# LoRA's first product taken from X operands that the layer's own products hold in SBUF, and products 6 and 7 of layer 0 swapped

## The diff under test

h is taken from the X operands of the products, which stand split in SBUF, in two halves per sample: for the first sample of a pair with the operands of P1 and P2, for the second with those of Q5 (whose X is a difference of two quarters, so that A's two halves are summed for the second half of h) and of the other sample's quarter, now in Q4. The first half is copied out of PSUM by ScalarE; the second is made in the same bank, 16 matmuls again, and VectorE adds the copy. The number of matmuls stays. P7 and Q4 change places. P2, Q4 and P7 begin their PSUM banks afresh where P2 and Q4 added onto what stood there (P7 did already), and VectorE adds the earlier sum while it reads them, at P2 in place of ScalarE; after P7 it adds the bank to the last quarter as well. Two quarters of the result now end with P7. GpSimd's accumulating loads of B belong to Q4 still, and so come before P7's plain ones.

```diff
-    P1, P2, Q5, P6, Q3, P7, Q4 = range(7)
+    P1, P2, Q5, P6, Q3, Q4, P7 = range(7)
+    FORMED = (Q5, P6, Q3, P7)
     ORDER = ((0, 0), (0, 1), (1, 1), (1, 0))
-    UNITS = 36
-    FIRST = (0, 8, 12, 20, 24, 28, 32)
-    WINDOW = (0, 3, 6, 7)
-    HPOS = (1, 2, 4, 5)
+    UNITS = 28
+    Y11, Y21, Y22, Y12 = range(4)
+    ENDS = (P2, Q3, P7, P7)
 ...
-        return j * UNITS + FIRST[p] + (WINDOW[q] if p in (P1, Q5) else q)
-    def h_unit(sample, g):
-        return (sample // 2) * UNITS + FIRST[Q5 if sample % 2 else P1] + HPOS[g]
+        return j * UNITS + 4 * p + q
+    def h_before(b, half):
+        j = b // 2
+        return (unit(j, Q5, 2), unit(j, Q4, 1))[half] if b % 2 else (unit(j, P1, 2), unit(j, P2, 1))[half]
+    def h_product(b, half):
+        return 7 * (b // 2) + ((Q5, Q4) if b % 2 else (P1, P2))[half]
+    h_at = {h_before(b, half): (b, half) for b in range(NB) for half in range(2)}
 ...
-    B_OF = {P2: 0, Q3: 2, P7: 4, Q4: 6}
+        return 8 * (pp // 7) + 2 * FORMED.index(pp % 7) + g + 1
+    B_OF = {P2: 0, Q3: 2, Q4: 4, P7: 6}
 ...
-        return unit(j, (P2, Q3, P7, Q4)[i // 2], 1 if i % 2 == 0 else 3)
+        return unit(j, (P2, Q3, Q4, P7)[i // 2], 1 if i % 2 == 0 else 3)
 ...
-        return j == 0 and p in (Q5, P6, P7, Q4)
+        return j == 0 and p in (Q5, P6, Q4, P7)
 ...
-    def part_step(j, p):
-        return unit(j, p, 3) + (9 if p == P2 or (p == Q4 and j < NP - 1) else 5)
+    def part_step(j, quarter):
+        if j == NP - 1:
+            return unit(j, ENDS[quarter], 3) + (5, 5, 4, 6)[quarter]
+        return unit(j, ENDS[quarter], 3) + (5, 5, 5, 9)[quarter]
 ...
+        behind = sb("behind", [P, 2 * S + CW + KT * RANK], F32)
+        h_half = [behind[:, b * S:(b + 1) * S] for b in range(2)]
 ...
-                    if j == 1 and p in (Q5, P6, P7, Q4):
+                    if j == 1 and p in (Q5, P6, Q4, P7):
                         wait_saved(sp, unit(0, p, q))
-                    load_raw(place_of["w", n], (a11, a12, w0_made[0, v], w0_made[1, v], a22, w0_made[2, v],
-                                                w0_made[3, v])[p])
+                    load_raw(place_of["w", n], (a11, a12, w0_made[0, v], w0_made[1, v], a22, w0_made[3, v],
+                                                w0_made[2, v])[p])
                     return
                 if p in (P6, Q4):
                     wait_saved(sp, unit(0, Q5 if p == P6 else P6, q))
-                load_raw(place_of["w", n], (a11, a12, a11, w0_made[0, v], a22, a21, w0_made[1, v])[p])
+                load_raw(place_of["w", n], (a11, a12, a11, w0_made[0, v], a22, w0_made[1, v], a21)[p])
                 if summed(j, p):
-                    load_raw(place_of["+", n], (None, None, a21, a22, None, a22, a12)[p])
+                    load_raw(place_of["+", n], (None, None, a21, a22, None, a12, a22)[p])
 ...
-            def hi_a(b, g):
-                hu = 4 * b + g
+            def hi_a(b, half):
                 act.wait_ge(a_loaded, 16 * (b + 1))
-                if hu >= 2:
-                    act.wait_ge(w_used, h_unit((hu - 2) // 4, (hu - 2) % 4) + 1)
-                nc.scalar.copy(a_rep[hu % 2][:, :, :, 0:RANK],
-                               a_in[:, g * UK:(g + 1) * UK, :].unsqueeze(2).broadcast_to([P, UK, REP, RANK])
-                               ).then_inc(a_hi_done, 1)
+                if b % 2 and half:
+                    act.wait_ge(a_summed, b // 2 + 1)
+                if 2 * b + half >= 1:
+                    act.wait_ge(h_half_summed, 2 * b + half)
+                for g in range(2):
+                    k = (0 if b % 2 else 2 * half) + g
+                    nc.scalar.copy(a_rep[g][:, :, :, 0:RANK],
+                                   a_in[:, k * UK:(k + 1) * UK, :].unsqueeze(2).broadcast_to([P, UK, REP, RANK])
+                                   ).then_inc(a_hi_done, 1)
+            def copy_h(b):
+                act.wait_ge(h_half_summed, 2 * b + 1)
+                if b >= 2:
+                    act.wait_ge(w_used, b_last(8 * (b // 2 - 1) + (7 if b % 2 else 3)) + 1)
+                nc.scalar.copy(h_half[b % 2], h_ps).then_inc(h_half_copied, 1)
             def hi_h(b):
-                act.wait_ge(w_used, h_unit(b, NG - 1) + 1)
+                act.wait_ge(h_added, b + 1)
                 nc.scalar.copy(h_rows[b % 2][:, :], h_ps).then_inc(h_hi_done, 1)
             def hi_b(t):
                 act.wait_ge(b_loaded, 16 * (t + 1))
-                if t % 8 >= 6:
-                    act.wait_ge(b_added, 16 * (2 * (t // 8) + t % 8 - 5))
+                if t % 8 in (4, 5):
+                    act.wait_ge(b_added, 16 * (2 * (t // 8) + t % 8 - 3))
                 if t >= 2:
                     act.wait_ge(w_used, b_last(t - 2) + 1)
-                if t % 8 in (4, 5):
+                if t % 8 in (6, 7):
                     nc.scalar.mul(b_rows[t % 2][:, :], b_in[:, :], -1.0).then_inc(b_hi_done, 1)
 ...
+                if n - 2 in h_at:
+                    b, half = h_at[n - 2]
+                    if half == 0:
+                        copy_h(b)
+                    else:
+                        hi_h(b)
 ...
-                if n - 2 in h_at and h_at[n - 2][1] == 3:
-                    hi_h(h_at[n - 2][0])
 ...
-            def lo_a(b, g):
-                hu = 4 * b + g
-                dve.wait_ge(a_hi_done, hu + 1)
-                nc.vector.tensor_tensor(a_rep[hu % 2][:, :, :, RANK:2 * RANK],
-                                        a_in[:, g * UK:(g + 1) * UK, :].unsqueeze(2).broadcast_to([P, UK, REP, RANK]),
-                                        a_rep[hu % 2][:, :, :, 0:RANK].bitcast(F32), ALU.subtract).then_inc(a_lo_done, 1)
+            def lo_a(b, half):
+                if b % 2 and half:
+                    dve.wait_ge(a_lo_done, 4 * b + 2)
+                    nc.vector.tensor_tensor(a_in[:, 0:2 * UK, :], a_in[:, 0:2 * UK, :], a_in[:, 2 * UK:4 * UK, :], ALU.add
+                                            ).then_inc(a_summed, 1)
+                for g in range(2):
+                    k = (0 if b % 2 else 2 * half) + g
+                    dve.wait_ge(a_hi_done, 4 * b + 2 * half + g + 1)
+                    nc.vector.tensor_tensor(a_rep[g][:, :, :, RANK:2 * RANK],
+                                            a_in[:, k * UK:(k + 1) * UK, :].unsqueeze(2).broadcast_to([P, UK, REP, RANK]),
+                                            a_rep[g][:, :, :, 0:RANK].bitcast(F32), ALU.subtract).then_inc(a_lo_done, 1)
+            def add_h(b):
+                dve.wait_ge(h_half_summed, 2 * b + 2)
+                dve.wait_ge(h_half_copied, b + 1)
+                nc.vector.tensor_tensor(h_ps, h_ps, h_half[b % 2], ALU.add).then_inc(h_added, 1)
 ...
                     k = 4 * c + m
                     bank = in_halves(ps[2 * c + m // 2][:, m % 2:m % 2 + 1, :])
-                    if p == Q3:
+                    if p == P2:
+                        dve.wait_ge(t1_copied, 4 * j + 2 * c + m // 2 + 1)
+                        nc.vector.scalar_tensor_tensor(rows_of(u, c, m), bank, bias[:, k:k + 1], rows_of(t1, c, m),
+                                                       ALU.add, ALU.add).then_inc(y11_made, 1)
+                    elif p == Q3:
                         nc.vector.scalar_tensor_tensor(rows_of(t1, c, m), bank, bias[:, 8 + k:9 + k], rows_of(t1, c, m),
                                                        ALU.add, ALU.subtract).then_inc(y21_made, 1)
-                    elif p == P7:
+                    elif p == Q4:
                         if m == 0:
                             dve.wait_ge(v5_less_u, 2 * j + c + 1)
+                        nc.vector.scalar_tensor_tensor(rows_of(v5, c, m), bank, bias[:, k:k + 1], rows_of(v5, c, m),
+                                                       ALU.add, ALU.add).then_inc(v5_plus_q4, 1)
+                    else:
                         nc.vector.scalar_tensor_tensor(rows_of(u, c, m), rows_of(u, c, m), bias[:, 8 + k:9 + k], bank,
                                                        ALU.add, ALU.subtract).then_inc(y22_made, 1)
-                    else:
-                        nc.vector.scalar_tensor_tensor(rows_of(v5, c, m), bank, bias[:, k:k + 1], rows_of(v5, c, m),
-                                                       ALU.add, ALU.add).then_inc(y12_made, 1)
 ...
+                if n - 2 in h_at and h_at[n - 2][1] == 1:
+                    add_h(h_at[n - 2][0])
+                    lo_h(h_at[n - 2][0])
 ...
-            def multiply_h(n):
-                b, g = h_at[n]
-                pe.wait_ge(w_hi_done, n + 1)
-                pe.wait_ge(w_lo_done, n + 1)
-                pe.wait_ge(a_hi_done, 4 * b + g + 1)
-                pe.wait_ge(a_lo_done, 4 * b + g + 1)
-                if g == 0:
-                    if b % 2 == 1:
-                        pe.wait_ge(y11_made, 8 * (b // 2) + 8)
-                    elif b > 0:
-                        pe.wait_ge(y12_made, 8 * (b // 2))
```

(141 more changed lines are left out.)

39 lines of the change are left out of this document (14 added, 25 removed).

## The program it belongs to

```python
def layer0(x, ids, W, bias, A, B):            # W 2048 x 2048, shared
    h = einsum('bsd,brd->bsr', x, A[ids])     # LoRA's first product
    return einsum('bsd,od->bso', x, W) + bias + einsum('bsr,bor->bso', h, B[ids])
x = x + layer0(x, itok_B_6_15, base_weight, base_bias, lora_A_w, lora_B_w)
x = x + einsum('bsi,boi->bso', x, weight[itok_B_3_7])   # layer 1
```

## Where the time went without the edit

| | before |
|---|---|
| time, median of 3 runs | 2610.51 us (2609.57 to 2612.61) |
| time of the profiled execution | 2609.1 us |
| its span | 2607.4 us |
| before the first matmul | 8.1 us |
| granted TensorE clock, mean | 0.994 |
| TensorE busy | 2541.3 us (97%), 11136 matmuls |
| VectorE busy | 1684.7 us (65%) |
| ScalarE busy | 1044.9 us (40%) |
| DMA | 634.13 MB, mean 243 GB/s |

### Its profile

One profiled execution on the slowest core, in us unless ns is written; L12 is line 12 of the kernel. 1 busy time (PEld: TensorE's weight loads), 2 busy tenths in 40 slices (PEclk: granted clock), 3 DMA queues, 4 the chain that ended last, 5 costly groups with the idle time before them and its releaser, 6 DMA issues.

```text
span 2607.4 us, 26771 instructions
## 1 busy us (share of the span) xinstructions
PE 2541.3 (97%) x11136; PEld 2096.0 (80%) x11136; DVE 1684.7 (65%) x942; ACT 1044.9 (40%) x687; POOL 139.6 (5%) x117
## 2 busy tenths in 40 slices
PE   8989989999999999999999999999999999999999
PEld 6767867788878888788888888888888888888887
DVE  5457565465654665555657777767767776776774
ACT  5313134422244322443224354454535445454542
POOL 0000000000000000000000100101010000101000
PEclk9999999999999999999999999999999999999999
DMA  8587896557765566655577886959678595967854
GB/s 315 194 296 287 298 356 265 205 197 250 245 238 195 209 231 238 234 203 219 205 251 258 259 289 182 350 162 299 233 225 292 179 351 164 290 238 224 297 174 133
DMA packets 138875, 634.13 MB, mean 243 GB/s; under 512 B 13956, under 2 KB 31492, under 8 KB 82692
## 3 DMA queue, kind: packets, MB, share of 16 engines
q1 hardware_dynamic: 112624, 571.58, 59.9%
q0 software_dynamic: 23680, 44.05, 9.6%
q10 hardware_dynamic: 2452, 16.79, 1.6%
HBM read 523.31 MB, written 109.05 MB: 243 GB/s over the span
## 4 chain that ended last, share of the span: by engine, by line
PE 85%; DMA 7%; DVE 3%; ACT 3%; issue 1%; SPq 1%; POOL 0%; ACTq 0%; DVEq 0%; POOLq 0%
PE ps L1257 15%; PE ps L1259 15%; PE ps L1260 15%; PE ps L1165 13%; PE ps L1167 13%; PE ps L1166 13%; DMA raw<-in_base_units 2%; ACT w_hi L698 2%; DMA w_made<-raw 1%; DMA raw<-in_x_units 1%; DMA k_raw<-in_weight_units 1%; PE ps L1175 1%; DVE w_lo L891 1%; DMA b_in<-in_lora_b_rows 1%; DVE xa L910 1%
## 5 line engine op out<-in xcount | busy, mean ns | idle before, releaser
L1165 PE MATMUL ps<-x_hi,w_hi 128*128 128x512 f32 x1776 | 696.4, 392 | 51.2 <-DVE x_lo L915 20.9
L1257 PE MATMUL ps<-w_hi,yc_hi 128*128 128x512 f32 x1792 | 697.3, 389 | 0.5 <-DVE c L1083 0.5
L1260 PE MATMUL ps<-w_hi,yc_lo 128*128 128x512 f32 x1792 | 697.1, 389 | 0.0
L1259 PE MATMUL ps<-w_lo,yc_hi 128*128 128x512 f32 x1792 | 697.1, 389 | 0.0
L1166 PE MATMUL ps<-x_lo,w_hi 128*128 128x512 f32 x1776 | 694.2, 391 | 0.0
L1167 PE MATMUL ps<-x_hi,w_lo 128*128 128x512 f32 x1776 | 694.0, 391 | 0.0
L891 DVE TENSOR_TENSOR w_lo<-raw,w_hi 128x2048 fp32r<-128x2048 f32 x143 | 328.6, 2302 | 333.6 <-ACT w_hi L698 333.0
L698 ACT CAST w_hi<-raw 128x2048 fp32r<-128x2048 f32 x143 | 272.5, 1911 | 526.6 <-PE ps L1167 297.0
L1165 PEld LDWEIGHTS ps<-x_hi,w_hi 128*128 128x128 f32 x1776 | 335.4, 189 | 128.5 <-ACT w_hi L698 40.8
L1257 PEld LDWEIGHTS ps<-w_hi,yc_hi 128*128 128x128 f32 x1792 | 336.3, 188 | 71.1 <-issue 1.2
L1259 PEld LDWEIGHTS ps<-w_lo,yc_hi 128*128 128x128 f32 x1792 | 336.3, 188 | 69.8
(11 more groups left out here) (72 smaller groups left out, 1414.8 us busy)
## 6 DMA issues: line engine op xcount, KB each, us to landing
k_raw<-in_weight_units SPq DMA_DIRECT2D x76, 1024.0 KB, 7.4
raw<-in_base_units SPq DMA_DIRECT2D x71, 1024.0 KB, 6.4
raw<-in_x_units SPq DMA_DIRECT2D x64, 1024.0 KB, 6.5
raw<-w_made SPq DMA_DIRECT2D x56, 1024.0 KB, 6.1
y_in<-y_parts SPq DMA_DIRECT2D x112, 512.0 KB, 6.7
raw<-in_weight_units SPq DMA_DIRECT2D x52, 1024.0 KB, 7.4
xa<-in_x_units SPq DMA_DIRECT2D x39, 1024.0 KB, 7.1
T<-in_weight_units SPq DMA_DIRECT2D x32, 1024.0 KB, 10.9
```

Of the source, the lines that this page charges most:

```text
L1165: nc.tensor.matmul(bank, wh[:, r, o], xh[:, r, :], start=first, stop=False, skip_group_check=True)
L1257: nc.tensor.matmul(bank, yh[:, k, s], kh[:, r, :], start=(starts and r == 0), stop=False, skip_group_check=True)
L1259: nc.tensor.matmul(bank, yh[:, k, s], kl[:, r, :], start=False, stop=False, skip_group_check=True)
L1260: mm = nc.tensor.matmul(bank, yl[:, k, s], kh[:, r, :], start=False, stop=(stops and r == UK - 1), skip_group_check=True)
```

## Timing with the edit

New time over old: 0.9961, so close to no change.

| | before | after |
|---|---|---|
| median of 6 runs | 2610.69 us | 2601.78 us (2598.93 to 2603.18) |
| ratio, 95% interval | | 0.9961 [0.9951, 0.9971] |
| profiled execution, its span | 2609.1, 2607.4 us | 2602.39, 2600.7 us |
| TensorE busy, matmuls | 2541.3 us, 11136 | 2540.9 us, 11136 |
| VectorE, ScalarE busy | 1684.7, 1044.9 us | 1659.5, 971.6 us |

The medians differ by 8.9 us; the interval of the ratio leaves out 1, so the gain is clear of the noise, small as it is. The last line of the table, from the first start of a matmul of layer 1 in the two profiles, splits the result: layer 0 became 25.1 us shorter, and layer 1, whose computation the change leaves alone, 18.4 us longer.

The account below looks back on a forecast made before the run. TensorE was taken to bound the kernel, busy 2541 of 2607 us, so only idle time and lower clock could move: 2610.5 - 14.8 - 3 - 14 - 7 + 5 = 2577 us, 8 times in 10 between 2561 and 2598.

Parts of the forecast that it names:

- waits behind the short streamed units in pairs 1 to 3: Pairs 1 to 3: twelve waits ending with a weight unit's split, 14.8 us, should all go.
- -3 at the start: First 62 us: of 4.1 us idle after the first matmul, 3 us counted as saved.
- -14 in pair 0: Pair 0, 124 to 248 us: of 28 us idle and lower clock, half saved, as four DMA megabytes vanish.
- the handovers of h: Before LoRA's second product: add, copy, two subtractions exceed 12 matmuls' cover; 0.6 us of wait, eight times, 5 us added.
- strongest counter-case: In-order engine behind a late load whenever h is wanted: eight handovers cost 5 us each, next pair delayed; 2620 us; slower 0.05.
- -7 us: End of pair 0: 11.3 us wait after loads of B; the swap, moving accumulating loads one product earlier, saves 7 us.
- product 7's longer reading of PSUM: Part of the case for 2620 us: after product 7 this reading delays the next pair; slower 0.05.

## Looking back

### Why the forecast of 2577 us missed

**Main cause.** The kernel became 0.34% faster (2610.7 to 2601.8 us) because two effects nearly cancel. With products 6 and 7 exchanged and the three products summed apart as in the change, but LoRA's first product still from streamed X, the kernel took 2631.2 us, 21.0 more than before; so, by difference, taking that product from SBUF brought 29.9 us. The exchange costs because layer 0's last product now ends two quarters of the result: VectorE forms the parts of both after layer 0's end, and SyncE, in program order, held an operand load of layer 1 behind their stores. Layer 1 took 1242.3 us instead of 1223.9. With that one load moved ahead of the last quarter's stores the kernel took 2588.5 us, 21.7 below before instead of 8.9, and layer 1 took 1232.1 us: 10.2 of its 18.4 lost us came back. What holds the other 8.2 isn't shown; waits of 3.5 and 3.5 us are left there.

**LoRA's first product from SBUF: right in mechanism; that the sum came so near is partly luck.** The forecast had -14.8 us for waits behind the short streamed units in pairs 1 to 3, -3 at the start, -14 in pair 0, +5 for the handovers of h, together -27; measured by difference were -29.9. The twelve short waits all went. At the start nothing was saved in this profile (3.9 us of waits against 4.1); the same stretch idled 0.5 to 2.4 us in five further kernels that take h from SBUF, so that term varies. Between 124 and 248 us the idle time fell by 14.1 us (21.3 to 7.3) and what the lower clock took from 7.5 to 1.8 (235 matmuls in 54.8 us where 53.0 would do): 28.8 us became 9.0. The kernel with the exchange alone had 19.2 us of idle and 7.2 us of clock there, so about 17 of the 20 us belong to this part, 3 more than forecast. By 372 us some 4 of them were lost again: from 124 to 372 us the changed kernel got 948 matmuls through and the kernel with the exchange alone 890, 13.1 us at 0.2255 us each. So a larger gain ahead of the long wait told below and the loss at it nearly make up for each other.

**The handovers: 5 us forecast, and a risk that came once.** VectorE's addition, ScalarE's copy and VectorE's subtractions of h were to cost 0.6 us of wait, eight times. Seven of the eight waits for h came to 2.7 us together, below that. The eighth, in product 6 of pair 0, was 14.9 us, with 3.8 us ahead of it: the forecast named such a late load behind an engine that works in order as its strongest counter-case, at all eight places. VectorE's addition stood behind an X load that waited for a buffer being saved, and ScalarE had stood 21.6 us for B. Without the loads of B for the second sample of pair 0 the kernel took 2589.0 us and that wait was 6.8 us. With h's steps placed ahead of the X operand it vanished, but 9.4 us came back in the pair's last product and the kernel took 2596.8 us.

**The wait in the last product of pair 0: read rightly, but the exchange didn't remove it.** The forecast put its 11.3 us down to loads of B and counted on the exchange for -7 us. The chain before bears the reading out:

```profile
318.44 8.78 DMA b_in<-in_lora_b_rows
328.00 8.67 DMA b_in<-in_lora_b_rows
338.10 1.23 DVE t L989
```

ScalarE stood idle for 22.7 us until it could split this B at 336.7 us, and VectorE formed the second quarter's parts (L989) right behind; that quarter's store, which had to be over too, had landed by about 331 us. No run left these loads out of the kernel before, so their price there isn't shown. With the exchange alone the wait was 14.9 us, and the loads of B were no longer in its last links: the store of the second quarter stood there, at 15.6 us. In the kernel with the whole change this product has no wait over 0.7 us, but the 14.9 us wait of product 6 comes ahead of it.

**The step that failed.** The forecast gave the exchange -7 us and had no term for where layer 0 meets layer 1; it mentioned product 7's longer reading of PSUM only for the next pair, in the counter-case. The exchange measured +21.0 us (with the three products summed apart, which no run parts from it). In the profiles 20.0 us lie in layer 1 (two waits of 16.0 us together, and the lower clock after them) and 3.5 in layer 0. That step alone is 28 us, more than the 24.8 us by which the forecast missed.

**The clock.** Behind the 14.9 us wait the matmuls stood 0.43 us apart, the granted clock of 248 to 310 us was 0.83, and 4.5 us went to it. By the Trainium skill, "TensorE: Matmul & The Clock Gate", Part 1, the clock has two levels, 1.2 and 2.4 GHz, and falls when the engine idles; the spacing agrees, 0.43 us after the wait against 0.23 us ahead of it.

**The queues.** In the changed kernel's trace VectorE ran nothing for 17.7 us while it waited for the split of B, with the splits of other operands behind it in its program. By the Trainium skill, "DVE: scalar operands, raw-bit mode, write accounting and state across instructions", section 5, VectorE's queue is one in-order queue; by that, the trace agrees.

### What to carry to other kernels

When an exchange of two steps makes two results end together at the last one, look first at what follows the last one: whose program holds the stores, and which load of the next stage stands behind them. Here one line's place was worth about 10 us of the 21 that the exchange cost. And a small step that TensorE needs within 3 us is worth trying in front of anything in its engine's program that can wait for a load, but the wait may come back at the next operand: here 14.9 us went, 9.4 came back, and the kernel gained 4.4. With the loads of B for that sample left out as well, layer 0 was even some 5 us longer with the step ahead than without.

### What was unexpected of the hardware

In the changed kernel a load of 512 KB took 18.8 us from issue to landing where layer 1 begins; over the whole run the loads of y, of that size, had a median of 6.9 us (6.7 before). In the 21 us around it, 1391 to 1412 us, the DMA engines moved 318 GB/s at a share of 0.99, with two 1 MB weight loads issued just ahead, which landed after 15.3 us. Moved ahead of those and of the last quarter's stores, the same load landed in 5.6 us, though the engines then moved 362 GB/s. A store of 512 KB from SBUF late in pair 0 landed within 15.5 us in the changed kernel and 10.6 us before; in the kernel without the loads of B for that sample, and with h's steps and the load of y ahead, it took 19.4 us.
